# A grouped convolution woven into four attentions, and token rows scattered from where they are made

## What was changed

The convolution no longer has a stage of its own. It runs in two halves of two images each (96 groups of four products instead of 48 of eight), in TensorE's program inside the first halves of images 2 and 3 (groups of images 0 and 1) and the second halves of images 0 and 1 (groups of images 2 and 3): 24 groups in each. A group's four products stand together, after every fourth QKV product, after each batch of keys and values, at the head of each of the 8 steps, three at once where a second half goes over to its steps, and in its tail. ScalarE evacuates even groups from bank 0 and VectorE odd groups from bank 1; the four mixed attentions use fewer banks for the rest. The ring in SBUF has 3 buffers. The bands are loaded twice as often.

Two more things change. `xs`, `rowbuf` and `sendbuf` are gone: sums go straight to `x1`, rows to `tokrows`, which has room for two images and from which GpSimd scatters, with the completion counted in four parts per image. Loops over images are unrolled, except for the first two first halves.

```diff
 def attention_pe(...):                       # half, b, convolve, between, ahead, along
...
                 if n + 2 < nk:
                     turn(n + 2)
+                convolve(1, 0)
...
             else:
                 pe.wait_ge(sm("agg_q_in"), b * 16 + 16)
+                convolve(3, 0)
             pe.wait_ge(sm(f"bd_ready{half}"), 2 * b + 2)
             numerators(0)
             numerators(1)
             for n in range(NB):
+                convolve(1, 0)
                 if n + 1 < NB:
                     numerators(2 * n + 2)
...
-                if along:
+                if along and not mixed(half, b):
                     along[0](n)
...
                 turn_back(n)
+                if along and mixed(half, b):
+                    along[0](n)
...
+            def convolve(groups, products):
+                for _ in range(4 * groups + products):
+                    g, t = divmod(made[0], 4)
+                    u = g % RING
+                    dy, dx = t // 2, t % 2
+                    made[0] += 1
+                    if t == 0:
+                        pe.wait_ge(sm(f"group_in{u}"), (g // RING + 1) * 16 * 3)
+                        if g >= 2:
+                            pe.wait_ge(sm("aggr_dve" if g % 2 else "aggr_act"), g // 2)
+                    grid = patch[:, u].rearrange("p (b y x) -> p b y x", b=2, y=GO)
+                    product = nc.tensor.matmul(ps[:, g % 2, :], band[:, u, (2 * dx + dy) * PT * BW:(2 * dx + dy + 1) * PT * BW],
+                                               grid[:, :, dy:dy + GA, dx:dx + GA], start=(t == 0), stop=(t == 3))
+                    if t == 3:
+                        product.then_inc(sm("conv_done"), 1)
...
-            with pe.Fori(0, GROUPS // RING) as it:
-                for u in range(RING):
...
-                    for im in range(2):
-                        for t in range(4):
...
+            first_half_pe(2, 3, convolve)
+            first_half_pe(3, None, convolve)
+            second_half_pe(0, None, convolve)
+            second_half_pe(1, 0, convolve)
...
 # GpSimd
-            with pool.Fori(0, B - 1) as b:
-                pause(pool, sm("rows_copied"), b * 16 + 16)
+            for b in range(B - 1):
                 pause(pool, sm("routed"), b + 1)
                 for k in range(TOP):
-                    set_meta(b, k)
                     for t in range(NT):
-                        send(k, t)
-                    sent(b, k)
-                pool.sem_inc(sm("rows_free"), 1)
+                        send(b, k, t)
...
 # SyncE
+            def serve(first, past):
+                for g in range(first, past):
+                    s, own, u = g // GROUPS, g % GROUPS, g % RING
+                    sp.wait_ge(sm("conv_done"), g + 1)
+                    if g + RING < 2 * GROUPS:
+                        load_group(g + RING)
+                    sp.wait_ge(sm("aggr_dve" if g % 2 else "aggr_act"), g // 2 + 1)
+                    dst = conv_out[own * DIM:(own + 1) * DIM, :, 2 * s * AG:2 * (s + 1) * AG].rearrange("o s n -> s o n")
+                    sp.dma_start(dst, sums[:, u]).then_inc(sm(f"aggr_stored{u}"), 16)
```

More of the change, by code:

```diff
@@ L38 @@
 XRING, YRING, HRING = 8, 4, 4
+RING = 3
+GROUPS = 3 * HEADS
+STEP_OF_QKV = 4
+SGRP = 4
 PAIRS = TILES // 2
@@ L261, in build, with mixed, num_rows, proj_bank @@
         DEPTH = 5
[L263 to L273, removed]
+        def mixed(half, b):
+            return isinstance(b, int) and (b < 2 if half else b >= 2)
+        def num_rows(half, b, m):
+            first = 2 if mixed(half, b) else 1
+            bank = (first, 2)[m % 2] if half == 0 and first == 1 else (first, 6)[m % 2]
+            return ps[:, bank, 0:2 * NW].rearrange("p (q w) -> p q w", q=2)
+        def proj_bank(half, b, n):
+            return 5 + n % 2 if half == 0 and not mixed(half, b) else 5
+        def ln_bank(c, n):
+            return 4 if isinstance(c, int) and c == B - 1 else 4 + 3 * (n % 2)
+        def ln_back_bank(c):
+            return 7 if isinstance(c, int) and c == B - 1 else 0
+        def x1_bank(b, n):
+            return 4 if mixed(1, b) else 2 + 2 * (n % 2)
+        def rows_bank(b):
+            return 3 if mixed(1, b) else 0
+        def rank_banks(b):
+            return (7, 7) if mixed(1, b + 1) else (1, 0)
         def kind_rows(j):
@@ L337, in _, with next_image @@
                          band_dram.rearrange("s (g c) w -> g s (c w)", c=DIM)).then_inc(sm("windows_stored"), 16)
-            with sp.Fori(0, B - 1) as b:
+            def next_image(b):
                 sp.wait_ge(sm("ln_turned"), b * NB + NB)
@@ L412, in _ @@
-            keep(B - 1)
+            def serve(first, past):
+                for g in range(first, past):
+                    s, own, u = g // GROUPS, g % GROUPS, g % RING
+                    sp.wait_ge(sm("conv_done"), g + 1)
[4 more added lines that the diff above has]
+                    sp.dma_start(dst, sums[:, u]).then_inc(sm(f"aggr_stored{u}"), 16)
@@ new lines, in all_stored @@
+            def all_stored(past):
+                for u in range(RING):
+                    sp.wait_ge(sm(f"aggr_stored{u}"), 16 * len(range(u, past, RING)))
+            next_image(B // 2)
+            sp.wait_ge(sm("windows_stored"), 16)
+            sp.wait_ge(sm("conv_in_stored"), 16 * 3 * 3)
+            for g in range(RING):
+                load_group(g)
+            serve(0, 6)
+            store_conv_in(B // 2)
+            serve(6, 30)
+            store_conv_in(B - 1)
+            serve(30, 40)
@@ new lines, in _ @@
+            sp.wait_ge(sm("kv_done0"), B * batches(0))
+            sp.wait_ge(sm("qr_ready"), B * NB)
+            sp.wait_ge(sm("conv_in_stored"), 16 * 3 * (B + 1))
+            all_stored(2 * HEADS)
+            load_agg(0, (1, 2))
+            serve(40, 50)
+            all_stored(GROUPS)
+            load_agg(0, (0,))
+            serve(50, 56)
+            pause(sp, sm("kv_done1"), NB)
+            load_agg(1, (1, 2))
+            serve(56, 66)
+            pause(sp, sm("num_done1"), UNITS)
@@ new lines, in _ @@
+            load_agg(1, (0,))
+            serve(66, 82)
+            pause(sp, sm("kv_done1"), 2 * NB)
+            all_stored(GROUPS + 2 * HEADS)
+            load_agg(2, (1, 2))
+            serve(82, 96)
+            pause(sp, sm("num_done1"), 2 * UNITS)
+            all_stored(2 * GROUPS)
+            load_agg(2, (0,))
+            pause(sp, sm("kv_done1"), 3 * NB)
+            load_agg(3, (1, 2))
+            pause(sp, sm("num_done1"), 3 * UNITS)
+            load_agg(3, (0,))
+            pause(sp, sm("kv_done1"), B * NB)
@@ L419, in _, with sent @@
                 sp.dma_start(place, w3[:, s * 128:(s + 1) * 128].rearrange("e h d -> h e d")).then_inc(sm("experts_in"), 16)
-            send(B - 1)
+            def sent(b):
+                for i in range(SGRP):
+                    pause(sp, *all_sent(b, i))
             def load_pair(p, u):
@@ L614, in ln_turn @@
                 pe.wait_ge(sm("x_in"), c * 16 + 16)
-            after(pe, "ln_normed", c * NB + n - 1)
+            if ln_bank(c, 0) == ln_bank(c, 1):
+                if n:
+                    pe.wait_ge(sm("ln_normed"), c * NB + n)
+            else:
+                after(pe, "ln_normed", c * NB + n - 1)
             for q in range(4):
-                last = nc.tensor.transpose(ps[:, 4 + 3 * (n % 2), q * 128:(q + 1) * 128], ln_tile(n, q), ident[:])
+                last = nc.tensor.transpose(ps[:, ln_bank(c, n), q * 128:(q + 1) * 128], ln_tile(n, q), ident[:])
             last.then_inc(sm("ln_turned"), 1)
@@ L662, in ln_stats @@
             for q in range(4):
-                last = nc.vector.bn_aggr(mv1[:, n % 2, q], st1[:, n % 2, q])
+                last = nc.vector.bn_aggr(mv[:, n % 2, q], st[:, n % 2, q])
             last.then_inc(sm("ln_mv"), 1)
@@ L676, in ln_out_dve, with attention_pe @@
                 ln_out(dve, nc.vector.tensor_copy, c, n).then_inc(sm("ln_out_dve"), 1)
-        def attention_pe(pe, half, b, between=None, ahead=None, along=None):
+        def attention_pe(pe, half, b, convolve, between=None, ahead=None, along=None):
             def turn(n):
@@ L703, in attention_pe @@
                     turn(n + 2)
-                if between and n == nk // 2:
+                convolve(1, 0)
+                if between is not None and n == nk // 2:
                     between()
@@ L713, in numerators @@
                 for q in range(2):
-                    last = nc.tensor.matmul(num_rows(half, m)[:, q], query(2 * m + q), bd, start=True, stop=True)
+                    last = nc.tensor.matmul(num_rows(half, b, m)[:, q], query(2 * m + q), bd, start=True, stop=True)
                 last.then_inc(sm(f"num_done{half}"), 1)
@@ L720, in turn_back @@
                     pe.wait_ge(sm(f"oc_ready{half}"), b * NB + n)
+                if half and mixed(1, b) and n >= DEPTH - 1:
+                    pe.wait_ge(sm("tnt_ready"), b * NB + n - DEPTH + 2)
```

(117 more changed lines are left out.)

341 lines of the change are left out of this document (140 added, 201 removed).

## The computation

```python
x = x + attention_block(_ln_c(x))          # layer norm over the channels
t = tokens(x);  t = t + ffn(_ln_t(t))      # 16384 tokens of 128
# attention_block
qkv = conv1x1(x, w_qkv)                    # 128 -> 384 channels
agg = conv1x1(depthwise5x5(qkv), w_pw, groups=48)
ms  = concat([qkv, agg])                   # 32 heads of 8: 16 from qkv, 16 from agg
q, k, v = relu(q), relu(k), [v, 1]
kv  = einsum('bhnd,bhne->bhde', k, v)
out = einsum('bhnd,bhde->bhne', q, kv);  out = out[..., :-1] / (out[..., -1:] + EPS)
out = conv1x1(out, w_proj) * scale + beta
# ffn: 16 experts, hidden 256, the two best of each token
hidden = silu(x @ w1[e]) * (x @ w2[e]);  y = sum_e gate_e * (hidden @ w3[e])
```

## Where the time went without the edit

| | |
|---|---|
| median of 3 runs | 1693.45 us (1688.06 to 1695.22) |
| the profiled execution | 1692.2 us, span 1690.4 us |
| TensorE matmul busy | 1325.3 us (78%) |
| VectorE, ScalarE, GpSimd busy | 672.2, 602.0, 583.3 us |
| convolution, L809 | 330.4 us busy, 768 records of 592 ns (two to a product) |
| scatters of token rows, L552 | 252.7 us busy, x256 |
| DMA | 240.40 MB, mean 142 GB/s |
| granted TensorE clock, whole run | 0.905 |

### One profiled run, no edit

One profiled execution on the slowest core, in us unless ns is written; L12 is line 12 of the kernel. 1 busy time (PEld: TensorE's weight loads), 2 busy tenths in 40 slices (PEclk: granted clock), 3 DMA queues, 4 the chain that ended last, 5 costly groups with the idle time before them and its releaser, 6 DMA issues.

```text
span 1690.4 us, 29064 instructions
## 1 busy us (share of the span) xinstructions
PE 1325.3 (78%) x7417; PEld 978.8 (58%) x7418; DVE 672.2 (40%) x1892; ACT 602.0 (36%) x1295; POOL 583.3 (35%) x632
## 2 busy tenths in 40 slices
PE   2777868698999999997775784618888889999943
PEld 2373646464444444466654573407877879999922
DVE  3354554634000001015554653543333334444465
ACT  3344444542000000035352442405454545666500
POOL 3222020000000000000167565666777776666600
PEclk9998999999999999998797876858999999999955
DMA  5891515045777777774541723634332333333288
GB/s 56 139 321 50 168 50 168 0 145 138 197 200 201 201 205 199 205 248 146 156 144 49 235 92 86 205 106 114 105 88 86 88 88 89 89 84 84 66 294 302
DMA packets 217005, 240.40 MB, mean 142 GB/s; under 512 B 55545, under 2 KB 193455, under 8 KB 215038
## 3 DMA queue, kind: packets, MB, share of 16 engines
q1 hardware_dynamic: 200062, 206.00, 43.4%
q0 software_dynamic: 16896, 33.86, 6.0%
HBM read 120.70 MB, written 107.94 MB: 135 GB/s over the span
## 4 chain that ended last, share of the span: by engine, by line
PE 50%; POOL 15%; issue 11%; DMA 10%; DVE 6%; ACT 4%; SPq 3%; DVEq 0%; POOLq 0%; ACTq 0%
PE ps L809 20%; POOL rows_dram L552 12%; PE ps L900 9%; PE ps L788 4%; PE ps L910 4%; POOL expert_out L572 2%; PE ps L699 2%; PE ps L730 2%; DMA arena<-expert_out 2%; DMA expert_out<-arena 2%; DMA rows_dram<-arena 2%; DMA arena<-in_x_dram 2%; ACT arena L648 2%; PE ps L714 2%; SPq L332 1%
## 5 line engine op out<-in xcount | busy, mean ns | idle before, releaser
L809 PE MATMUL ps<-arena 128*128 128x512 f32 x768 | 330.4, 592 | 1.2 <-DVE x L1157 1.2
L572 POOL DMA_INDIRECT expert_out<-arena x272 | 268.1, 986 | 113.6 <-issue 90.8
L552 POOL DMA_INDIRECT rows_dram<-arena x256 | 252.7, 987 | 85.2 <-issue 78.5
L900 PE MATMUL ps<-arena 128*128 128x128 f32 x2176 | 269.3, 278 | 0.0
L900 PEld LDWEIGHTS ps<-arena 128*128 128x128 f32 x2176 | 255.8, 193 | 1.4 <-issue 0.5
L809 PEld LDWEIGHTS ps<-arena 128*128 128x128 f32 x768 | 145.2, 189 | 186.4 <-issue 186.4
L547 POOL COPY arena<-arena 128x32 int32<-128x32 int32 x8 | 2.2, 279 | 632.8 <-DVE arena L1342 581.0
L1098 ACT COPY arena<-arena 128x512 f32 x272 | 168.2, 618 | 82.5 <-issue 54.9
L1428 DVE TENSOR_TENSOR arena<-arena,ps 128x512 f32<-128x512 f32 x136 | 93.6, 688 | 244.5 <-ACT arena L1093 235.1
L714 PE MATMUL ps<-arena 128*128 128x144 f32 x512 | 93.2, 312 | 94.3 <-DVE arena L1148 89.7
L714 PEld LDWEIGHTS ps<-arena 128*128 128x128 f32 x512 | 79.5, 205 | 130.2 <-DVE arena L1148 100.0
(11 more groups left out here) (160 smaller groups left out, 1657.8 us busy)
## 6 DMA issues: line engine op xcount, KB each, us to landing
conv_in<-arena SPq DMA_DIRECT2D x12, 2312.0 KB, 19.3
arena<-conv_in SPq DMA_DIRECT2D x48, 578.0 KB
conv_out<-arena SPq DMA_DIRECT2D x48, 512.0 KB, 7.0
arena<-conv_out SPq DMA_DIRECT2D x12, 2048.0 KB, 11.5
arena<-rows_dram SPq DMA_DIRECT2D x272, 65.0 KB, 1.8
arena<-expert_out SPq DMA_DIRECT2D x32, 512.0 KB, 5.6
arena<-windows SPq DMA_DIRECT2D x96, 128.0 KB
arena<-in_x_dram SPq DMA_DIRECT2D x4, 2048.0 KB, 8.3
```

What stands on the lines that cost most here:

```text
L552: nc.gpsimd.indirect_dma_start(rows_dram[:, :], bass.IndirectOffsetOnAxis(ap=slot[:, k, t:t + 1], axis=0), sendbuf[:, t], None).then_inc(s ...
L572: nc.gpsimd.indirect_dma_start(expert_out[:, :], bass.IndirectOffsetOnAxis(ap=xrow[:, u, k, C:C + 1].bitcast(I32), axis=0), yr[:, u % YRIN ...
L809: last = nc.tensor.matmul(ps[:, 2 * u + im, :], band[:, u, (2 * dx + dy) * PT * BW:(2 * dx + dy + 1) * PT * BW], grid[:, 2 * im:2 * im + 2 ...
L900: last = nc.tensor.matmul(ps[:, 2 * (u % 2) + n // 2, at_col:at_col + 128], w_up[:, u % 2, k, n * 128:(n + 1) * 128], xt[:, u % 2, k], sta ...
```

## Measured

Slower: a run takes 3.3% more time than it did.

The changed kernel takes 1746.35 us (median of 4 runs, 1743.97 to 1748.26) against 1690.76 us before (median of 4): ratio 1.0328, 95% interval [1.0294, 1.0362]. It is slower by some 56 us, where 1629 us had been forecast.

What follows compares the result with a forecast made beforehand. The prediction took TensorE to bound the convolution, chains between engines the attentions, and GpSimd's scatters the last three second attentions. It summed 888 us to image 2's second attention, 200 and 541 to 1629 us, range 1585 to 1675.

Steps and rivals of the forecast that it cites:

- the price of the four mixed attentions: First halves of images 2 and 3 at 160 and 145 us, second halves of images 0 and 1 at 165 and 160.
- what they save is the idle time that they fill: In four attentions, the 384 products, moved four (3.4 us) at a time, are not shortened but fill idle time.
- that sum: Whole kernel: 888 us to image 2's second attention, 200 to the experts' first product, 541 for the rest, 1629 us.
- 200 us forecast: Image 2's second attention to the experts' first product: 170 us of scatters for two images, some 30 us ahead of them.
- its full 3.4 us: In the dense parts (QKV, keys and values), a group of four products costs its full time, 3.4 us.
- Fewer PSUM banks: In the four mixed attentions, fewer banks were counted as included in the 160, 145, 165 and 160 us.
- a third of its time: In the attentions' steps, a group of four products (3.4 us) costs perhaps a third of its full time.
- 82.6 us of products to an attention: Each of four attentions receives 24 groups of four products, 3.4 us a group, 82.6 us.
- The 24: From image 2's second attention to the experts' first product, 224 us before becomes about 200; the scatters give back 24.
- 925 us: Where image 2's second attention was taken to start before the change, against 876 to 888 us after it.
- the 103 us to an image: Second attentions bounded by GpSimd: 85 us for 64 scatters, 103 us with a copy of the rows and two landings.
- The slower way that the prediction gave: Pieces delay the steps' chain: four attentions take 80 us more, scatters give back 24, about 1710 us; slower had chance 0.07.

## Afterwards

### Why the prediction was wrong

The kernel was forecast at 1629 us and took 1746.35 us, on the other side of the time before. The step that failed is the price of the four mixed attentions, "what they save is the idle time that they fill": they were put at 630 us in all and took 740.8. No term of that sum was for the group loads, which come late there. The sum let image 2's second half begin at 888 us; it began at 992.8. The steps behind were near: 200 us forecast and 209.2 measured from image 2's second half to the experts' first product, 541 and 540.2 from there on.

Of the 110.8 us that the four attentions took beyond the forecast, 52.0 went when groups 3 to 95 loaded nothing (688.8 us), and another 40.6 when ScalarE and VectorE also evacuated each group behind the next batch's copy (648.2 us). The last 18.2 us stayed.

**The main cause is late loads.** Before, TensorE worked through the convolution while nothing but its own loads and stores was on the DMA engines, except for two loads of the first image's results at its end. Now groups are due every 5 to 11 us all through the attentions, and so are the attentions' own bulk transfers: 7 MB of `conv_in` per image and 6 MB of `conv_out`. While one of those runs, the DMA engines are full (share 1.07, 294 GB/s over 24 us) and a ring of three, two groups ahead, does not last. TensorE waits 47.0 us for patches, in seven waits of up to 11.9 us. With the bulk transfers cut to a sixteenth and all group loads kept, those waits were 1.1 us and the kernel took 1687.87 us, 58.5 less; with no loads for groups 3 to 95 it took 1691.95 us, 54.4 less. Either is as much as the whole loss of 55.6 us against before. Both leave transfers out that the kernel before makes, so they price the late loads and are no faster kernels. With most of the bulk issued at full size by GpSimd it took 1744.33 us, so it is the bytes and not the order in one queue. The Trainium skill says that DMAs of different issuing engines run on the same 16 DMA engines and interleave ("DMA: Bandwidth & Descriptors", Issuing engines are not separate DMA queues). The trace agrees: 48.2 us of waits for patches with the other queue, 47.0 with SyncE's.

The prediction named no DMA in the mixed attentions, though the trace of before shows it: a share of 0.72 in the convolution, and 0.57 and 0.45 in the two second halves that it was to be added to.

**There was little idle time to fill, and the weaving did not fill it.** Before, the four attentions and the convolution took 643.3 us, and TensorE was idle for 61.5 us of the four attentions. That is all that filling could save, beside the 23 us by which its other work became shorter. The prediction took 160, 145, 165 and 160 us for the mixed attentions; they took 194.6, 175.7, 184.4 and 186.1 us. Even with group loads left out and the evacuation behind the next copy they took 648.2 us, so the weaving, with its smaller set of banks, saved nothing. Three things cost more than the prediction had for them:

- In the batches of keys and values a group was to cost its full 3.4 us. A batch took 1.8 us before and takes some 7 us with its group, so the group cost up to 5.2 us, since ScalarE and VectorE evacuate it in program order ahead of the copies that the next batch needs. With the evacuation set behind the next copies (and no group loads) the kernel went from 1691.95 to 1655.69 us.
- Fewer PSUM banks were named and given no number of their own. With the convolution back in its own stage, the smaller set of banks and its order of steps alone took the kernel from 1753.32 to 1785.82 us, 32.5 us, all of it in the second halves of images 0 and 1 (14.0 and 18.2 us): turning back the sums and turning `x1` wait for ScalarE's copy and norm, which share a bank with them.
- In the steps a group was to cost a third of its time, 1.15 us. From one projection to the next, the mean of seven steps went from 5.5 to 7.7 us in image 2's first half, and from 4.4 to 8.4 us in image 0's second half. So a group cost two thirds of its 3.44 us in the one and more than all of it in the other. One of the longest steps of image 0's second half was 5.1 us before:

```profile
776.52 1.06 PE L849 MATMUL ps<-gw,arena 128*128 128x16 f32 x8 [0.85 <-ACT arena L1065]
...
781.65 1.06 PE L849 MATMUL ps<-gw,arena 128*128 128x16 f32 x8 [0.85 <-ACT arena L1065]
```

  and such a step is 11.5 us after, the waits first and the piece behind them:

```profile
722.64 0.63 PE L870 MATMUL ps<-ident,x 128*128 128x128 f32 x4 [2.17 <-ACT arena L1128]
...
723.11 5.30 PE L826 MATMUL ps<-arena 128*128 128x512 f32 x8
...
733.33 0.67 PE L745 MATMUL ps<-ident,arena 128*128 128x128 f32 x4 [2.65 <-ACT arena L1119]
...
734.65 4.87 PE L826 MATMUL ps<-arena 128*128 128x512 f32 x8
```

  The piece starts without a wait, right behind the product before it, and the waits of the step come all the same. Setting the four products apart gave 13.6 us (1655.69 to 1642.09 us, both without group loads), all of it in the second halves. So the place at the head explains a part of this.

**The products are dearer.** The sum counted 82.6 us of products to an attention, at the full clock. They took 367.4 us in all instead of 330.4.
**The scatters gave more than forecast.** The prediction expected 24 us, 224 to 200, from scattering out of the rows' own place. The last two second halves and the routing took 259.5 us before and 209.2 after, 50.3 less. The 24 was mis-sized because image 2's second half was put at 925 us, where the trace of before has it at 889.7. In the same way the 103 us to an image was a stretch across two halves: images 1 and 2 took 81.9 and 99.0 us. With the convolution in a stage of its own that part took 217.2 us, so 42.3 of the 50.3 us come without the weaving. Which edit gives them, the copies left out or the unrolled loops, was not tried.

The slower way that the prediction gave (the piece fills no idle time, the 32 steps also grow by 2.5 us each on fewer banks, 1710 us) had part of the mechanism, in the second halves, and not the late loads. Its sum is off too: 80 us more and 24 us given back, counted from 1692 us before, make 1748 us and not 1710. That this is close to the measured time would have been luck.

Left open: whether a deeper ring, or bulk transfers in smaller pieces between the groups, would bring the loads in time, and what share of the slow clock in the second halves is due to the piece, the waits or the banks.

### What to carry to other kernels

Work moved out of a dense stage takes its loads with it: lay the DMA share of the place where it goes beside what the loads add, and look for bulk transfers that will run at the same time, since a ring of three did not outlast one here and another queue did not help. Add up the engine's idle time in that place first (61.5 us here): filling can give back little more. Put filler work in front of a wait rather than in one piece where the engine waits for nothing (13.6 us here), and its evacuation behind the copies that the next batch needs (36 us). Count the PSUM banks that the filler takes as a price of its own (32.5 us) and measure it with the filler left out.

### What the runs showed of the hardware

- Issuing a DMA is not free when the DMA engines are full: the two band loads of a group take SyncE 1.10 us to issue and took 10.36 us behind the 7 MB store, and 9.90 us when GpSimd had issued that store.
- With the convolution in a stage of its own, 801 KB per group in 128 to 289 KB transfers came through every 4.57 us, at 185 GB/s and a DMA share of 0.60, while in the changed kernel the 7 MB store ran with the loads at 294 GB/s. A share below one did not mean that the loads came in time: TensorE waited 81.2 us for them in that stage.
